# Next chunk's x parts ahead of the query work, and the last chunk's front inversion moved, in a fused four-layer kernel

### What does this kernel compute?

```python
xn = ln(x, g_norm)
q = (xn @ Wq).reshape(b, n, H, DH).transpose(0, 2, 1, 3)
kv = xn @ Wkv
k, v = kv[..., :DH], kv[..., DH:]
...
q = l2norm(q) * q_scale          # layers 1 and 3 alone
k = l2norm(k) * k_scale
sim = jnp.einsum('bhid,bjd->bhij', q, k) * SCALE
...
return ln(out @ Wout, g_out)
```

### What was edited?

On ScalarE, the high parts of the next x come ahead of the copy (and square) of that step's product, and on VectorE their low parts come ahead of the norms of that step. For the last chunk's front inversion, VectorE's part is in step 38, behind that step's query norms and ahead of its low parts, where it was first in step 39; ScalarE's copy stays in step 40 but goes behind the last square. The null logits' norms of the last chunk move from step 46 to step 43. No operation is added or taken away.

```diff
--- before.py
+++ after.py
@@ -1421,8 +1421,10 @@
                         norms(chunk(g, 12), chunk(g, 12) == SPLIT)
                     if g == SPLIT * ITEMS + 8 and normed:
                         norms(SPLIT, False)
-                    if normed and inverted(g, 14) is not None:
+                    if normed and inverted(g, 14) is not None and inverted(g, 14) != SPLIT:
                         inverse_copy(inverted(g, 14))
+                    if chunk(g, 9) is not None and chunk(g, 9) + 1 < NCH:
+                        x_high(chunk(g, 9) + 1)
                     if g <= N:
                         c, i, q = item(g - 1)
                         if i == VALUE:
@@ -1431,8 +1433,8 @@
                             key_copy(c)
                         elif normed:
                             query_copy(c, i, q)
-                    if chunk(g, 9) is not None and chunk(g, 9) + 1 < NCH:
-                        x_high(chunk(g, 9) + 1)
+                    if normed and inverted(g, 14) == SPLIT:
+                        inverse_copy(SPLIT)
                     if chunk(g, 4) is not None:
                         values_out(chunk(g, 4))
                     for c, i in due(g, R_AT + 2 if normed else 1):
@@ -1551,15 +1553,19 @@
                 for g in range(1, LAST):
                     if chunk(g, 4) is not None:
                         null_logits(chunk(g, 4))
-                    if normed and inverted(g, 13) is not None:
+                    if normed and inverted(g, 13) is not None and inverted(g, 13) != SPLIT:
                         inverse(inverted(g, 13))
+                    if chunk(g, 9) is not None and chunk(g, 9) + 1 < NCH:
+                        x_low(chunk(g, 9) + 1)
                     for c, i in due(g, R_AT + 1) if normed else ():
                         if i == KEY:
                             key_norms(c)
                         else:
                             query_norms(c, i, c * NPAIR + i - 2)
-                    if chunk(g, 9) is not None and chunk(g, 9) + 1 < NCH:
-                        x_low(chunk(g, 9) + 1)
+                    if normed and inverted(g, 12) == SPLIT:
+                        inverse(SPLIT)
+                    if normed and inverted(g, 13) == SPLIT + 1:
+                        null_norms(SPLIT)
                     for c, i in due(g, R_AT + 2 if normed else 1):
                         if i == KEY:
                             key_low(c)
@@ -1569,7 +1575,7 @@
                         statistics(chunk(g, 1) + 1)
                     if chunk(g, 4) is not None and chunk(g, 4) + 1 < NCH:
                         standardize(chunk(g, 4) + 1)
-                    if normed and chunk(g, 16) is not None:
+                    if normed and chunk(g, 16) is not None and chunk(g, 16) != SPLIT:
                         null_norms(chunk(g, 16))
                 own.settle()
 
```

### What did one profiled run look like?

How to read it: one execution, slowest core, us unless ns; L and a number is a source line. 1 busy time by engine, 2 the same in 40 slices (tenths; PEclk the granted TensorE clock), 3 DMA queues, 4 the chain that set the end, 5 groups by cost and what they waited for, 6 DMA issues and landing times. The chain is left out here.

```text
span 2166.6 us, 39267 instructions
## 1 busy us (share of the span) xinstructions
PE 1955.9 (90%) x12122; PEld 1437.1 (66%) x12122; DVE 1659.9 (77%) x4092; ACT 1345.3 (62%) x2921; POOL 1044.4 (48%) x1309
## 2 busy tenths in 40 slices
PE   5999496999999998589999999985796999999988
PEld 4888464666666668466666666675564666666668
DVE  4787856888888886657888887858567888888857
ACT  2222566677777774247777776744575777777753
POOL 0443213566766662305666665624024666766633
PEclk8999698899999999898999999997797999999999
DMA  3731068333333343386888888841466433333333
GB/s 108 213 111 47 2 233 299 91 120 120 119 120 120 120 152 115 104 294 201 246 252 251 249 253 253 249 155 46 123 226 201 132 117 118 118 117 118 118 117 117
DMA packets 248074, 339.38 MB, mean 157 GB/s; under 512 B 28694, under 2 KB 154780, under 8 KB 247868
## 3 DMA queue, kind: packets, MB, share of 16 engines
q1 hardware_dynamic: 247868, 336.86, 49.7%
HBM read 250.62 MB, written 102.91 MB: 163 GB/s over the span
## 5 line engine op out<-in xcount | busy, mean ns | idle before, releaser
L1698 POOL TENSOR_SCALAR at_row<-at_row,at_inv 128x769 f32<-128x769 f32 (+7 forms) x384 | 696.6, 1814 | 413.0 <-DVE at_inv L1854 411.5
L1897 ACT ACTIVATE at_row<-at_row,at_nmax 128x769 f32<-128x769 f32 (+7 forms) x768 | 595.3, 775 | 217.8 <-DVE at_nmax L1871 210.4
L1871 DVE CUSTOM_DVE_ANT_0 at_row<-at_s,bias,at_row 128x768 f32<-128x768 f32 (+7 forms) x768 | 614.4, 811 | 56.3 <-PE at_s L1802 33.5
L1814 PE MATMUL at_t<-ident,at_row 128*128 128x128 f32 x3456 | 530.1, 281 | 2.2 <-ACT at_pt L1892 1.5
L1814 PEld LDWEIGHTS at_t<-ident,at_row 128*128 128x128 f32 x3456 | 390.1, 141 | 206.4 <-issue 111.3
L1801 PE MATMUL at_s<-k_hh,q_hl 128*128 128x512 f32 (+3 forms) x1152 | 461.3, 401 | 33.9 <-SPq L1762 23.0
L1829 PE MATMUL at_o<-at_pt,v 128*64 128x256 f32 (+3 forms) x2688 | 455.7, 455 | 1.7 <-DVE at_pt L1709 1.7
L1802 PE MATMUL at_s<-k_lp,q_h 65*128 65x512 f32 (+3 forms) x1152 | 393.2, 353 | 0.0
L1892 ACT ACTIVATE at_pt<-at_t 128x512 f32<-128x512 f32 (+2 forms) x576 | 309.3, 537 | 116.5 <-PE at_t L1814 114.4
L1709 DVE COPY at_pt<-at_t 128x384 f32<-128x384 f32 (+3 forms) x576 | 281.1, 488 | 114.7 <-PE at_t L1814 113.9
L1829 PEld LDWEIGHTS at_o<-at_pt,v 128*64 128x64 f32 x2688 | 161.0, 136 | 161.3 <-issue 96.9
(11 more groups left out here) (253 smaller groups left out, 2811.5 us busy)
## 6 DMA issues: line engine op xcount, KB each, us to landing
q_dram<-o_in SPq DMA_DIRECT2D x76, 512.0 KB, 3.9
bias<-bands_dram SPq DMA_DIRECT2D x64, 512.0 KB, 5.8
q_hl<-q_dram SPq DMA_DIRECT2D x96, 256.0 KB, 4.2
q_hl<-q_dram SPq DMA_DIRECT2D x192, 128.0 KB, 3.1
bands_dram<-brow_dram SPq DMA_DIRECT2D x2, 8192.0 KB, 32.2
bias<-corners_dram SPq DMA_DIRECT2D x256, 64.0 KB, 4.7
bias<-in_fside SPq DMA_DIRECT2D x32, 448.0 KB, 4.1
q_h<-q_dram SPq DMA_DIRECT2D x48, 256.0 KB, 4.9
```

Of the source, the lines that this page charges most:

```text
L1698: return eng.tensor_scalar(cells(u), cells(u), inv[:, u % RING:u % RING + 1], None, ALU.mult)
L1814: last = eng.transpose(t_ps[m % NTR][:, c * P:(c + 1) * P], weights(u)[:, here:here + P], t["ident"][:])
L1871: eng.tensor_tensor_reduce(out=weights(u), in0=s_ps[u % 2][:, 0:width], in1=bt[:, lo:lo + width], scale=-1.0, scalar=null_cell(u)[:, 0:1], ...
L1897: eng.activation(cells(u), cells(u), ACT.Exp, scale=-1.0, bias=nmax[:, i:i + 1], accum_out=rsum[:, i:i + 1]).then_inc(s["exp"], 1)
```

### How fast was the old version?

| | |
|---|---|
| measured, median of 3 | 2171.32 us |
| profiled execution | 2168.78 us, span 2166.6 us |
| TensorE (PE) busy | 1955.9 us, 90% |
| VectorE (DVE) busy | 1659.9 us, 77% |
| ScalarE (ACT) busy | 1345.3 us, 62% |
| GpSimd (POOL) busy | 1044.4 us, 48% |
| DMA | 339.38 MB, mean 157 GB/s |

### What was predicted before the run?

TensorE was taken to pace the normed projections, with the stores as the brake. 2 x (4.5 + 0.3 - 0.7) = 8.2 us, some 8.5 with the rounding of the waits, gave 2162.8 us, range 2159.0 to 2167.5.

### Did it help?

About level: a run takes 0.31% less time than it did.

The changed kernel takes 2162.78 us (median of 18 runs, 2158.89 to 2167.63), where the kernel before took 2169.66 us in the same series (18 runs, 2162.29 to 2174.65). The ratio is 0.9969 with a 95% interval of 0.9959 to 0.998, so the change takes 6.9 us off, 0.3%. The profiled execution has a span of 2159.7 us, where the one before had 2166.6 us.

A forecast was written before the change was run, and what follows sets the result against it.

The forecast's parts named there:

- The stops: TensorE's waits at chunk boundaries of both normed projections: three of 1.5 us go in each, 4.5 us each, 9 us both.
- the query copy is not delayed: At the chunk boundary, ScalarE's query copy loses nothing to the earlier high parts, as its product comes at 1586.55 anyway.
- the low parts end ahead of the chunk's last product: At the chunk boundary, VectorE's low parts end near 1587.4, before TensorE's last product of the chunk ends at about 1588.1.
- Part comes back through the stores: Loads come only 3 us earlier, compute 4.5; up to 1.5 us per projection returns as longer wait, 0.7 counted.
- the nulls: Null logits' norms moved earlier in the last chunk: 0.3 us less at the end of each normed projection.
- the earlier inversion and its later copy cancel: Last chunk: the earlier inversion removes TensorE's 1.88 us wait, but its copy stands later on ScalarE; no gain counted.
- all three as new ahead of the copy: Last chunk, ScalarE: the inversion copy now stands behind a 1.22 us store wait and a copy and square of 1.1.
- The front half of the inversion as no gain: Last chunk of the normed projections: moving the front inversion earlier was counted as no gain.
- layer 2, which has no norms, stays: The projection of layer 2 has no norms, so its time was to stay unchanged.

### Why was the prediction right, and where its terms were off?

**The cause.** In the two normed projections TensorE stopped at each of three chunk boundaries for the low parts of the next x, which waited for high parts that ScalarE wrote only after a query copy and square. Putting the high and low parts first in their step removes all six stops. With that alone the kernel took 2159.94 us where the one before took 2166.93 (ratio 0.9961, 0.9946 to 0.9975); with the rest of the change alone it took 2166.11 (0.9993, 0.9983 to 1.0002). The x parts are the whole of the measured 0.3%.

**The time.** I forecast 2162.8 us, and it is 2162.78. That close a hit is luck. I reckoned from 2171.32, the median of 3 runs, and over 18 runs the kernel before took 2169.66, so a gain of 8.5 us was forecast and 6.9 us measured. Two terms were mis-sized in opposite directions, and the sum itself came to 8.2 us and was rounded up to 8.5.

**The stops, forecast at 1.5 us each and 9 us in all: 1.8 us each and 10.8 us.** The row of the wait says 1.46 us, but it counts from the modelled end of a matmul that takes 0.39 us, while the next one normally starts 0.23 us behind it. In layer 3 the last product of the old chunk started at 1587.72 and the first of the new one at 1589.58, 1.86 us from start to start, and it is 0.23 us now: 1.63 us. Behind it the twelve matmuls and the gap up to the next sums also run a little closer (1582.56 to 1585.37, 2.81 us, instead of 1589.58 to 1592.56, 2.98 us). A stop is to be measured from start to start.

**That the query copy is not delayed: right.** It still waits 0.30 us for its product. That the low parts end ahead of the chunk's last product was right as well: 1581.99 against a last start at 1582.33.

**Part comes back through the stores: right in kind, too small in size. This is the term that failed.** Finished queries go to memory through slots, and ScalarE waits for a slot until its store has landed. I took 0.7 us per projection as the growth of that wait, half of the 1.5 us that I had put as its bound, without a row that gave the half, and set 0.3 us for the nulls against it, 0.8 us net in all. By the issue of the store of query 16 (store 16 below; the last chunk is then running) 10.8 us had been gained, and from there to the last pair of stores the profiles are 4.5 us longer (3.0 in layer 1, 1.5 in layer 3). Counted from the start of the projection in layer 1, the compute came 5.3 us earlier, but the slot's store landed only 3.3 us earlier (86.66 against 89.92 us). ScalarE's wait for it grew by the whole of this difference, from 1.2 to 3.3 us, and from 1.2 to 2.6 us in layer 3. That is 3.5 us of the 4.5, where I had counted 1.4. With the four 512 KB loads of bias rows issued 13.6 us earlier in the projection, while the DMA engines were 10% busy, both waits vanish and the changed kernel takes 2152.08 us (ratio to before 0.9925, 0.9912 to 0.9938).

**What stands behind that wait was not in the sum.** I let the earlier inversion and its later copy cancel. ScalarE copies the front inverse only behind the slot wait, a query copy and the last square, and TensorE waited 4.9 us in one piece for that copy. From the end of the slot wait to the last sums it is 0.7 us more over both projections than before; the sums are those of TensorE over the last squares. I had named all three as new ahead of the copy; but in the kernel before the copy stood behind the slot wait as well, and only the copy and the square are new. Moving the copy ahead of the wait brought TensorE's wait down to 0.7 us, but the last square then kept TensorE for 2.7 us, and 1.8 us was won over both projections. The last 0.3 us came behind the start of the last sums, where the nulls' earlier place and a lower clock of TensorE in layer 1 (last section) work against each other.

**The front half of the inversion as no gain: right as measured, and not for good.** Moved alone, with the nulls, it is worth 0.8 us in the medians, within the noise. Beside the moved x parts it cost 2.4 us in the profiles: counted from store 16, the last sums begin that much later over both projections than with the x parts alone. Behind these sums the whole change is 1.1 us shorter than the x parts alone, and what differs there in the lists is the earlier place of the nulls; by that, 0.3 us per projection was too little for them. In the kernel before, the slot wait was hidden behind the late inversion: moving the loads there brought nothing (2171.28 against 2168.31 us, 1.0007, 0.9996 to 1.0018), and the copy of the front inverse started 8.5 us behind store 16 with and without them. With the loads moved in both, the last chunks of the changed kernel are 4.5 us shorter than those of the one before (44.84 against 49.37 us). Of these, 3.0 us lie ahead of the last sums, where the inversion acts; the rest, behind them, holds the nulls and a lower clock of the one before. No run moved the inversion and the loads without the x parts.

**That layer 2, which has no norms, stays: right.** From the load of its mask to its first query load it took 45.5 us before and 46.0 us after.

How much of the last chunk's loss is due to TensorE's clock stays open: 4.2 us of the 4.5 had been lost when the last sums began, but two matmuls ahead of them already took 1.22 us in place of 0.73 at the lower clock, and no run changed the clock alone.

### What carries over to other kernels?

When an engine stops for a producer that idles a moment earlier, look at the order within the producer's step: two blocks exchanged were worth 10.8 us of TensorE's time here. Then follow what the earlier compute runs into. If what it runs into comes earlier by less, the wait there grows by the whole difference (5.3 less 3.3 us in layer 1), and everything behind it on the same in-order engine comes later too. Of two waits that end at about the same time, one hides the other: taking the 1.2 us wait for the store away from the kernel before brought nothing. Test such changes together before dropping one.

### What did the runs show of the hardware?

**The clock and the sums.** Eight matmuls on the last squares took 1.06 us in layer 1 before and 1.94 us after. Busy time and granted clock (the last figure but two), 5 us stretches at the same place, changed kernel first, then the one before:

```profile
354.86:359.86 5.00, 3.55 (x11) 1.21 (x12) 2.04 (x3) 2.31 (x5) 1.27 (x1) 0.53 1.05 408
```

```profile
355.27:360.27 5.00, 2.36 (x11) 1.18 (x9) 4.16 (x8) 3.13 (x8) 1.74 (x2) 1.00 1.05 403
360.27:365.27 5.00, 2.79 (x15) 1.06 (x15) 4.27 (x9) 3.32 (x7) 3.19 (x3) 0.97 0.98 378
```

TensorE had idled 4.93 us in the changed kernel, and its granted clock was 0.53, near the lower level (1.2 GHz of 2.4), where before it was 1.00 and 0.97. In layer 3 the sums took 1.76 us before already, and 1.94 us after. The longest idle times alone do not settle when it falls: in the kernel before with the loads moved, waits of 1.89 and 0.69 us came ahead of the sums in layer 1, the same as before within 0.01 us, and its sums took 1.94 us too.

The Trainium skill, "TensorE: Matmul & The Clock Gate", section "Wait — 56ns, not 53.3ns?", gives 215.7 ns from start to start for 512 columns at the full clock. By this trace it is 0.23 us with weight loads between, near the page, and it is this spacing and not the 0.39 us of a row against which a stop is counted.

**A small VectorE operation held by GpSimd.** The last step of the back inversion, 128x80 elements with both inputs in SBUF, takes 0.24 us in most places. In the changed kernel with the loads moved it took 1.22 us, beside a GpSimd subtraction that ended at 1628.67:

```profile
1625.80 2.87 POOL L1592 TENSOR_TENSOR o_in<-wo_raw,o_in 128x512 fp32r<-128x512 f32 x2 [1.68 <-ACT o_in L1341]
...
1627.55 1.22 DVE L1517 TENSOR_TENSOR bias<-pj_inv,bias 128x80 fp32r<-128x80 f32 x1
```

It ended at 1628.77, 0.1 us behind GpSimd. In layer 1 of the kernel before it took 1.22 us as well. The Trainium skill, "SBUF — State Buffer", section "SBUF: two separate sides", says that a VectorE operation with two SBUF inputs and a GpSimd operation that reads SBUF take one shared port pair in turn, each for its whole length; the trace agrees. So this operation, for which TensorE waits, can come up to 1 us later by when GpSimd happens to be busy.
